# Splitting index scores, top-64 search, mask and two layer norms into finer stages of a common order, in an 8-core decoder layer

### Which function is being tuned?

```python
x = x + self_attention(layernorm(x))        # 16 heads, 4 key/value groups, sparse
x = x + cross_attention(layernorm(x), ctx)  # 16 heads of 16, 120 context rows
x = x + feed_forward(layernorm(x))          # 8 experts of 128, 2 chosen by groups

# inside self_attention: which 64 keys a query may see
s = einsum('blhd,bsd->blhs', qI, kI) + bi               # 4 index heads
I = einsum('blh,blhs->bls', wI, sigmoid(s))
_, idx = top_k(I, 64)
```

### Which lines change?

The stage of the index scores (two heads of a tile) becomes one stage for each head, a_s0.h and a_s1.h. A round of the search (both tiles' maxima, then both replacings) becomes four stages, a_m0, a_r0, a_m1 and a_r1, and the mask one stage for each tile. The norms' five first steps become five stages (a_ns, x_ns, c_ns), and the third norm c_n2, with its Newton steps, 14. A dependency between steps of one engine becomes a wait on a counter ahead of the later step, where before the engine waited right after the earlier one. Both lists are reordered; f_gt and x_xt, and several c_ stages, also change their pass. The operations and their shapes stay, except that the mask is made in two halves.

```diff
-    b_s.6~ b_m.6.1~ b_pj.0.1 b_g.2~ b_e.6~ b_o.2~ b_h.1~ a_tk.0~ b_m.7.0~ b_h.2~ b_n.6~ b_t.4.0~ b_m.7.1~ b_t.4.1~
...
+    b_n.6~ b_e.6~ b_s.6~ b_t.4.0~ a_ns.4~ a_m0.2~ b_s.7~ x_norm b_t.4.1~ b_og.0 b_e.7~ a_m1.0~ x_kv~ a_r0.2~ a_r1.0~
+    b_o.3~ a_m0.3~ a_m1.1~ a_norm~ b_g.3~ a_r0.3~ a_r1.1~ b_og.1 b_g.4~ b_n.7~ b_pj.1.0 a_m1.2~ b_o.4~ a_m0.4~
...
-    w_down~ c_l.0.1~ c_s.0.1~ f_gt~ c_s.1.0~ c_s.1.1~ f_cp~ f_rt.0~ c_re.0~ f_gu.0~ f_rt.1~ f_gv.0~ f_g2~ c_xb~
-    f_rt.2~ c_ct~ c_p.0.0~ f_rt.3~ c_e.0.1~ f_rt.4~ f_gu.1~ f_rt.5~ c_s.2.0~ f_rt.6~ c_l.1.0~ c_s.2.1~ f_rt.7~
...
-    f_hh.3~ c_ng c_q.0~ f_hh.4~ f_gu.7~ f_h.6~ f_gv.7~ c_q.1~ f_h.7~ f_cb.3~ f_hh.5~ c_w~ c_s.0.0 c_l.0.0 c_n2~
-    f_hh.6~ f_hh.7~ c_x2~ c_norm f_dn.0~ f_dn.1~ c_v~ c_x3~ c_e.0.0
+    c_ns.4~ c_s.2.0~ f_g2~ c_s.2.1~ c_s.3.0~ c_e.2.0~ f_rt.0~ c_r.0~ f_rt.1~ f_rt.2~ c_s.3.1~ f_rt.3~ f_rt.4~
+    f_gu.0~ f_rt.5~ c_ct~ f_rt.6~ c_re.0~ f_rt.7~ f_gv.0~ w_down~ f_rt.8~ c_kb.0~ c_e.2.1~ f_rt.9~ f_gu.1~ f_rt.10~
...
+    c_rb.1~ c_oh.1~ c_o.1~ f_hh.3~ f_cb.2~ f_hh.4~ f_gu.7~ f_h.6~ f_gv.7~ c_q.0~ f_cb.3~ f_h.7~ c_w~ f_hh.5~ c_n2.0~
+    c_s.0.0 c_n2.1~ c_s.0.1 f_hh.6~ c_xb c_n2.2~ c_q.1~ c_n2.3~ c_n2.4~ c_l.0.0 c_ns.2 c_n2.5~ c_v~ c_n2.6~ c_n2.7~
+    c_n2.8~ c_l.0.1 c_n2.9~ c_n2.10~ f_dn.0~ c_n2.11~ c_n2.12~ c_n2.13~ c_x2~ f_hh.7~ c_s.1.0 c_e.0.0 c_s.1.1
+    f_dn.1~ c_e.0.1 c_x3~ c_p.0.0 c_ns.3 c_e.1.0 c_l.1.0 f_gt c_e.1.1 c_norm c_l.1.1
...
-                elif kind == "a_tk":
-
-                    for t in range(T):
-                        nc.vector.max(top8[:, t, :], score[:, t, :]).then_inc(s_own["dve"], 1)
-                    for t in range(T):
-                        own[0] += 1
-
-                        dve.wait_ge(s_own["dve"], own[0])
-                        nc.vector.match_replace(score[:, t, :], top8[:, t, :], score[:, t, :], TAKEN)\
-                            .then_inc(s_own["dve"], 1)
...
+                elif kind in ("a_m0", "a_m1"):
...
+                        dve.wait_ge(struck[t], k * NTK + n)
+                    nc.vector.max(top8[:, t, :], score[:, t, :]).then_inc(topped[t], 1)
+                elif kind in ("a_r0", "a_r1"):
+                    n, = a
+                    t = int(kind == "a_r1")
+                    dve.wait_ge(topped[t], k * NTK + n + 1)
+                    nc.vector.match_replace(score[:, t, :], top8[:, t, :], score[:, t, :], TAKEN).then_inc(struck[t], 1)
...
-                    link(norm_guess(x2n, stats2, mv2, var2, nt2, rstd2))
-                    for n in range(3):
-                        link(nc.vector.scalar_tensor_tensor(nt2[:, :], rstd2[:, :], -0.5, rstd2[:, :], ALU.mult, ALU.mult))
-                        link(nc.vector.tensor_tensor(nt2[:, :], nt2[:, :], var2[:, :], ALU.mult))
-                        link(nc.vector.scalar_tensor_tensor(rstd2[:, :], nt2[:, :], 1.5, rstd2[:, :], ALU.add, ALU.mult))
+                    n, = a
...
+                        dve.wait_ge(n2_step, k * N2 + n)
+                    if n < NG:
+                        ins = norm_guess(n, x2n, stats2, mv2, var2, nt2, rstd2)
...
+                    ins.then_inc(n2_step, 1)
```

More of the change, by code:

```diff
@@ L126 @@
 NTK = KSEL // 8
+NG, N2 = 5, 14
 LATE = {"~": 1, "^": -1}
@@ L152 @@
-    b_m.6.0 x_ct w_split.7~ w_split.8~ b_n.5
+    b_n.6~ b_e.6~ b_s.6~ b_t.4.0~ a_ns.4~ a_m0.2~ b_s.7~ x_norm b_t.4.1~ b_og.0 b_e.7~ a_m1.0~ x_kv~ a_r0.2~ a_r1.0~
+    b_o.3~ a_m0.3~ a_m1.1~ a_norm~ b_g.3~ a_r0.3~ a_r1.1~ b_og.1 b_g.4~ b_n.7~ b_pj.1.0 a_m1.2~ b_o.4~ a_m0.4~
+    b_t.5.0~ b_t.5.1~ a_r1.2~ a_r0.4~ b_h.3~ b_t.6.0~ w_next.2~ a_m1.3~ b_pj.1.1 a_r1.3~ b_t.6.1~ a_m0.5~ b_qx.0
+    b_o.5~ a_r0.5~ b_h.4~ b_t.7.0~ a_m1.4~ b_kx.0 b_g.5~ a_m0.6~ a_r1.4~ a_r0.6~ b_t.7.1~ a_m1.5~ a_xn b_g.6~ b_h.5~
@@ new lines @@
+    x_q.0~ x_xn a_m0.7~ a_r1.5~ b_h.6~ x_ns.0^ b_og.2 b_g.7~ b_o.6~ a_r0.7~ a_m1.6~ b_mk.0 x_q.1~ b_o.7~ b_og.3
+    a_r1.6~ b_h.7~ w_split.0~ a_xt w_split.1~ b_m.0.0 b_s.0 x_ns.1^ a_m1.7~ b_m.0.1 b_kx.1 w_next.3~ w_split.2~
+    b_qx.1 a_r1.7~ b_w1a~ b_w1b~ b_n.0 b_mk.1 b_e.0 a_iq b_s.1 b_m.1.0 a_ik w_split.3~ b_e.1 b_m.1.1 b_pj.2.0
+    b_pj.2.1 b_m.2.0 w_split.4~ a_si.0 a_th.0.0 b_m.2.1 a_s0.0 b_s.2 b_n.1 a_s0.1 b_m.3.0 a_s0.2 b_m.3.1 a_th.0.1
+    b_t.0.0 b_n.2 a_s0.3 x_xt b_g.0 b_t.0.1 b_s.3 w_next.4~ b_pj.3.0 w_split.5~ b_e.2 x_ct b_e.3 b_o.0 b_pj.3.1
@@ L153 @@
+    w_next.0 b_qx.2 b_kx.2 a_si.1 b_w0~ w_next.1 a_ns.0 a_m0.0 b_t.1.0 b_t.1.1 a_ns.1 b_t.2.0 b_h.0 a_r0.0 x_ns.2^
+    a_th.1.0 b_m.4.0 b_n.3 b_t.2.1 b_s.4 b_m.4.1 b_kx.3 b_qx.3 a_s1.0 b_g.1 b_e.4 a_th.1.1 a_ns.2 x_ns.3^ b_o.1
+    b_m.5.0 b_s.5 x_ns.4^ w_split.6~ b_h.1 b_n.4 a_s1.1 b_vg^ b_t.3.0 a_m0.1 b_m.5.1 b_pj.0.0^ b_pj.0.1^ b_g.2
+    a_ns.3 b_e.5 b_m.6.0 b_o.2 b_n.5 b_t.3.1 b_m.6.1 w_split.7~ b_m.7.0 a_s1.2 b_h.2 b_m.7.1 a_r0.1 w_split.8~
+    a_s1.3
 """)
-assert sorted(s[2] for s in SELF_ORDER if s[0] == "a_tk") == list(range(NTK))
+assert all(sorted(s[2] for s in SELF_ORDER if s[0] == n) == list(range(NTK)) for n in ("a_m0", "a_r0", "a_m1", "a_r1"))
@@ L155 @@
 assert sum(s[0] == "b_o" for s in SELF_ORDER) == G * T
-ONCE, LAST = ("w_split", "w_down"), ("w_next", "x_norm", "x_xn", "x_ct", "x_xt", "x_kv", "x_q")
+ONCE, LAST = ("w_split", "w_down"), ("w_next", "x_norm", "x_ns", "x_xn", "x_ct", "x_xt", "x_kv", "x_q")
 AHEAD = {"a_": 1, "b_": 0, "c_": 1, "f_": 0}
-AHEAD.update(w_split=2, w_down=1, w_next=0, x_norm=0, x_xn=0, x_ct=0, x_xt=0, x_kv=0, x_q=0)
-AHEAD.update(dict.fromkeys(("a_norm", "c_ct", "c_kv", "c_kb", "c_norm", "c_xn", "c_xt", "c_q", "c_v"), 2))
+AHEAD.update(w_split=2, w_down=1, w_next=0, x_norm=0, x_ns=0, x_xn=0, x_ct=0, x_xt=0, x_kv=0, x_q=0)
@@ L165, in pipeline @@
+AHEAD.update(dict.fromkeys(("a_norm", "a_ns", "c_ns", "c_ct", "c_kv", "c_kb", "c_norm", "c_xn", "c_xt", "c_q", "c_v"), 2))
 def pipeline(order, batches):
@@ L233, in self_attention @@
         w_hi, next_hi, next_halved = sem("w_hi"), sem("next_hi"), sem("next_halved")
-        mask_made = sem("mask_made")
+        mask_made = [sem("mask_made0"), sem("mask_made1")]
+        added, topped, struck = ([sem(f"{n}{t}") for t in range(T)] for n in ("added", "topped", "struck"))
         stages = pipeline(SELF_ORDER, batches)
@@ L282, in _ @@
                 fa.wait_drained(sp, ("si", batches - 1, T - 1, j))
-            sp.wait_ge(mask_made, batches)
+            for made in mask_made:
+                sp.wait_ge(made, batches)
             sp.dma_start(both.cin[0:LC, :], ctxt[0]).then_inc(both.ctx_in, 16)
@@ L330, in _ @@
                 elif kind in ("a_norm", "x_norm"):
-                    pool.wait_ge(guess, k + 1 + (kind == "x_norm"))
+                    pool.wait_ge(guess, NG * (k + 1 + (kind == "x_norm")))
                     for n in range(3):
@@ L559, in link, with norm_guess @@
                 dve.wait_ge(s_own["dve"], own[0])
-            def norm_guess(k):
-                for t in range(T):
-                    i = nc.vector.bn_stats(stats[:, t, :], x1[:, k, t, :])
-                link(i)
-                for t in range(T):
[L566 to L576, removed]
+            def norm_guess(k, n):
+                if n == 0:
+                    for t in range(T):
+                        i = nc.vector.bn_stats(stats[:, t, :], x1[:, k, t, :])
+                elif n == 1:
+                    for t in range(T):
+                        i = nc.vector.bn_aggr(mv[:, t, :], stats[:, t, :])
+                elif n == 2:
+                    i = nc.vector.tensor_scalar(var[:, :], mv[:, :, 1], EPS, None, ALU.add)
+                elif n == 3:
+                    i = nc.vector.tensor_scalar(nt[:, :].bitcast(I32), var[:, :].bitcast(I32), 1, None,
+                                                ALU.logical_shift_right)
+                else:
+                    i = nc.vector.tensor_scalar(rstd[:, :].bitcast(I32), nt[:, :].bitcast(I32), -1.0, float(MAGIC),
+                                                ALU.mult, ALU.add)
+                i.then_inc(guess, 1)
             for s in stages:
@@ L592, in _ @@
                         nc.vector.tensor_scalar(half[:, :], cst[:, K_BI:N_K1], 0.5, None, ALU.mult).then_inc(halved, 1)
-                elif kind == "a_norm":
-                    if k:
+                elif kind in ("a_ns", "x_ns"):
+                    n, = a
+                    row, k = (0, batches) if kind == "x_ns" else (k, k)
+                    if k == 0 and n == 0:
+                        dve.wait_ge(first_in, 16)
+                    if k == 1 and n == 0:
                         dve.wait_ge(rest_in, 16)
-                        norm_guess(k)
+                    if k or n:
+                        dve.wait_ge(guess, k * NG + n)
+                    norm_guess(row, n)
                 elif kind == "w_next":
@@ L609, in _ @@
                                                 ALU.subtract).then_inc(both.next_split, 1)
-                elif kind == "x_norm":
-                    norm_guess(0)
                 elif kind in ("a_xn", "x_xn"):
@@ L689, in _ @@
```

(118 more changed lines are left out.)

### Where does the old version spend its time?

One profiled execution on the slowest core, in us unless ns is written; L12 is line 12 of the kernel. 1 busy time (PEld: TensorE's weight loads), 2 busy tenths in 40 slices (PEclk: granted clock), 3 DMA queues, 4 the chain that ended last, 5 costly groups with the idle time before them and its releaser, 6 DMA issues. The chain is left out here.

```text
span 421.1 us, 9995 instructions; the slowest of 8 cores (416.9 to 421.1 us)
## 1 busy us (share of the span) xinstructions
PE 378.7 (90%) x3096; PEld 327.1 (78%) x3096; DVE 349.8 (83%) x1427; ACT 263.3 (63%) x860; POOL 203.7 (48%) x345
## 2 busy tenths in 40 slices
PE   0767899999999999999998993976999999999897
PEld 0757888779987899878886782754989798898896
DVE  2589999997799977999898477767999999899593
ACT  2472499854798546985489763933863876395232
POOL 2027277960679616697288855522054227015114
PEclk9998999999999999999998996696999999999999
DMA  7930200020000200000200003001001001000000
GB/s 192 315 111 2 75 2 3 2 76 2 2 2 2 71 6 2 2 2 1 54 2 1 2 2 135 12 20 29 15 15 36 26 7 32 26 2 2 26 0 27
DMA packets 9852, 14.13 MB, mean 34 GB/s; under 512 B 3976, under 2 KB 7496, under 8 KB 9672
## 3 DMA queue, kind: packets, MB, share of 16 engines
q1 hardware_dynamic: 9800, 13.49, 10.9%
HBM read 11.70 MB, written 1.05 MB: 30 GB/s over the span
## 5 line engine op out<-in xcount | busy, mean ns | idle before, releaser
L374 POOL TENSOR_TENSOR s_sm<-s_sm,s_rinv 128x512 f32<-128x512 f32 x64 | 65.2, 1040 | 48.0 <-DVE s_rinv L788 46.6
L521 ACT ACTIVATE s_sm<-s_sm,s_nm 128x256 f32<-128x256 f32 x128 | 63.6, 504 | 8.4 <-DVE s_nm L779 7.8
L779 DVE CUSTOM_DVE_ANT_0 s_sm<-s_ps,s_mb 128x256 f32<-128x256 f32 x128 | 47.5, 418 | 7.6 <-PE s_ps L820 6.2
L1380 ACT ACTIVATE w_raw<-w_raw,x_nmx 128x120 f32<-128x120 f32 x128 | 48.5, 382 | 7.7 <-DVE x_nmx L1614 7.7
L1750 PE MATMUL x_ps<-x_x2th,wh 128*128 128x256 f32 (+1 forms) x136 | 40.8, 300 | 3.0 <-DVE x_x2tl L1483 3.0
L1750 PE MATMUL x_ps<-x_x2th,wl 128*128 128x256 f32 (+1 forms) x136 | 39.0, 286 | 0.0
L1750 PE MATMUL x_ps<-x_x2tl,wh 128*128 128x256 f32 (+1 forms) x136 | 38.8, 285 | 0.0
L1002 PE MATMUL s_ps<-idn,s_sm 128*128 128x128 f32 x256 | 36.9, 281 | 0.0
L535 ACT ACTIVATE s_pt<-s_ps 128x512 f32<-128x512 f32 x64 | 35.0, 594 | 2.4 <-PE s_ps L820 1.2
L820 PE MATMUL s_ps<-s_pt,s_va 128*64 128x256 f32 x256 | 35.4, 399 | 0.0
L1002 PEld LDWEIGHTS s_ps<-idn,s_sm 128*128 128x128 f32 x256 | 28.4, 142 | 8.5 <-issue 5.8
(11 more groups left out here) (228 smaller groups left out, 1294.1 us busy)
## 6 DMA issues: line engine op xcount, KB each, us to landing
w_raw<-in_w SPq DMA_DIRECT2D x8, 385.0 KB, 4.2
s_sm<-in_w SPq DMA_DIRECT2D x4, 512.0 KB, 9.7
s_pt<-in_w SPq DMA_DIRECT2D x2, 512.0 KB, 9.7
s_g1t<-in_w SPq DMA_DIRECT2D x2, 512.0 KB, 11.2
w_raw<-in_w SPq DMA_DIRECT2D x1, 1024.0 KB, 7.6
x<-in_x SPq DMA_DIRECT2D x1, 768.0 KB, 15.1
x_kbd<-front_r SPq DMA_DIRECT2D x48, 15.0 KB, 1.8
out_dram<-x_ob SPq DMA_DIRECT2D x3, 256.0 KB, 2.2
```

The source lines that it names most:

```text
L374: nc.gpsimd.tensor_tensor(two, two, rinv[:, u % DEEP, 2 * j:2 * j + 2].unsqueeze(2) .broadcast_to([P, 2, L]), ALU.mult).then_inc(pr_ready[ ...
L521: ins = nc.scalar.activation(sm[:, u % DEEP, h, :], sm[:, u % DEEP, h, :], ACT.Exp, bias=nm[:, u % DEEP, h:h + 1], scale=-1.0, accum_out=r ...
L779: ins = nc.vector.tensor_tensor_reduce(out=sm[:, u % DEEP, h, :], in0=fb.bank(s)[:, i * L:(i + 1) * L], in1=mb[:, t, :], scale=-SCALE, sca ...
L1380: ins = nc.scalar.activation(lm[:, t, h, :], lm[:, t, h, :], ACT.Exp, bias=nmx[:, t, h:h + 1], scale=-1.0, accum_out=sm[:, t, h:h + 1])
```

### What were the times without the change?

| | us |
|---|---|
| time, median of 3 runs | 421.11 (420.1 to 422.31) |
| profiled execution's own time | 422.87 |
| span of the slowest core (1) in that execution | 421.1 |
| TensorE matmul busy | 378.7 (90%) |
| VectorE busy | 349.8 (83%) |
| ScalarE busy | 263.3 (63%) |
| GpSimd busy | 203.7 (48%) |

### Did it help?

Change in run time: +4.0%.

| | before | changed |
|---|---|---|
| time, median of 4 runs each, us | 421.71 (420.1 to 462.23) | 440.64 (435.14 to 456.11) |
| profiled execution: time, span of the slowest core, us | 422.87, 421.1 | 440.19, 438.4 |

The ratio is 1.0402, with a 95% interval of 1.0223 to 1.0582: slower by 4%. The forecast was 416.6 us.

What follows compares the result with a forecast made beforehand. TensorE was taken to set the pace in both steady halves, with gains only at the hand-over: 421.1 - 3.5 - 1 - 1 + 1 = 416.6 us, range 411 to 423.

Steps and rivals of the forecast that it cites:

- both steady halves run at full clock: Middle of self attention and of cross attention with feed-forward: TensorE sets the pace, busy 48.00 of 48.00 and 44.36 of 45.00 us.
- Search, scores, mask and the self-attention norms lie in slack, so nothing comes of them.: In the steady halves VectorE has 4 to 6 us to spare, so splitting these stages finer gains nothing.
- The 4.2 us wait for the context DMA goes, -3.5 us.: At the hand-over, the second element's context transpose waits for its DMA, which would land under earlier-pass work: about -3.5 us.
- The clock recovers at the hand-over, -1 us.: With idle time gone the clock falls for less long; 4.60 us of matmuls at 0.50 would be 2.3; counted -1.
- The c_x3 wait shrinks by 1 us.: The first c_x3 waits 5.2 us for the third norm; TensorE gets the next element's logits to do before it: -1.
- The rival: Eight maxima between third-norm steps delay c_x3 2.2 us per element, 8.9 in all: 425.5 us; slower by over 0.5%: chance 0.2.
- New small waits, +1 us.: In the reordered lists, new small waits were expected to cost +1 us.

Runs made afterwards that it cites:

- the whole change on the third chip: The changed kernel, unedited, run again on a third chip beside the kernel before: 421.93 us median of 13 runs; eleven of them at ratio 1.0002.

### Why was the prediction wrong?

The forecast was 416.6 us (411 to 423), a gain of 4.5 us; the changed kernel took 440.64.

**The main cause is TensorE's granted clock.** In pairs of neighbouring cores it falls to 0.81 while TensorE is in full work: in the traces at 35.5 us for about 160 us, at about 298 us to the end, or at 403.5 us for the last 15 us. In the profiled execution the pair that fell at 35.5 us took 438.3 and 438.4 us, the six other cores 416.1 to 419.9; from 122 to 170 us the slowest core did 349 matmuls where that of the kernel before did 400. The step of the prediction that failed is that both steady halves run at full clock: it took the clock of steady work for granted at 1.00 and priced only its fall after idle time; a third level that comes in full work was in none of its terms. That it comes with the change and not with chance alone shows on one chip, where all 6 runs of the changed kernel had such pairs and none of 13 runs of the kernel before. That it does not come with the change alone shows on another, where the same changed program was free of it in 11 of 13 runs, at a ratio of 1.0002 (0.9986 to 1.0017), while none of 17 runs of the kernel before met it. The kernel before can meet it too: on a further chip one of its 24 runs did, at 464.56 us.

What sets it off is open. Filling TensorE's gap at 33 us does not do it alone (the kernel before with that edit: 1.0015, no pair low in 10 runs, on the chip on which the changed kernel always fell). The long stop of TensorE at 41 us did not bring the fall at 35.5 us, which came before it; with the norm moved up and the stop cut to 2.1 to 2.5 us all 6 runs still had low pairs, in the one that was traced from about 298 us on. With pauses of some 3.4 and 1.0 us set into the dense work ahead of that stop, 3 of 4 runs still fell. With either new list alone no run fell, 9 and 10 of them, but on a chip on which the whole change was not run; there the old self list with the new cross list fell in 2 of 10 runs once three transposes of the cross list were moved.

The Trainium skill, in "TensorE: Matmul & The Clock Gate" (section "Seeing it yourself"), names a peak-current limiter that takes a whole die to 13/16 of the clock, and calls it dependent on the data. The level agrees with the 0.81 here (13/16 is 0.8125). The reach does not: cores 0 and 1 fell to a mean of 0.899 while cores 2 and 3 of the same die stayed at 0.967 and 0.951. The measurement decides.

**The sum would have been too hopeful without it.** On the chip where the clock held in 11 of 13 runs, the change was worth nothing in these, not 4.5 us. Point by point, from one profile of each kernel with the clock up:

- *Search, scores, mask and the self-attention norms lie in slack, so nothing comes of them.* To the start of the cross logits nothing came of them, 255.0 us before and 255.4 after (medians of the eight cores). But the slack holds only in the steady middle, where TensorE is busy 48.00 of 48.00 us in both kernels. At the start, where the second element's projections wait for its norm, VectorE is on the path: with the search steps and two projections set ahead of it, TensorE stands 6.8 to 7.2 us instead of at most 1.5, and the second element begins 4.7 us later. An estimated 2.2 us of this are a single step of that norm, which took 2.38 us instead of 0.17 at a time when VectorE had no gap. The new list wins the 4.7 us back by the hand-over from self attention to the second half. With the norm moved up, TensorE began it at 41.9 us instead of 46.9 and the cross logits no earlier, at 256.1. With the order of before and only the finer stages (and the new cross list) the first half ended 2.9 us earlier (252.1 for 255.0 us) and the kernel was 0.6% faster (0.9941): so the finer stages seem to have some worth that the new self order spends, though they were not run without the new cross list.
- *The 4.2 us wait for the context DMA goes, -3.5 us.* The wait, 1.6 to 4.2 us in the eight cores, went, and little time with it: TensorE now waits 2.2 to 3.6 us for the exponentials of the first softmax and 1.3 to 1.5 us for its maxima. From the first cross logits to the input of the third norm the cores whose clock is back early took 23.3 us before and 23.4 to 23.5 after, the others 25.3 to 26.4 and 25.3, so at a like clock 0 to 1.1 us is won. This is the term of the sum that failed: a chain of ScalarE and VectorE ends just behind the DMA, and the wait moved there. That is read from the waits; the softmax was not sped up alone to test it.
- *The clock recovers at the hand-over, -1 us.* From 260 to 266 us it stands at 0.50 in six of eight cores before, and in two of eight after, and the cores above 0.50 are some 2 us earlier at the third norm's input. That the change brings this is not shown, as with the old self list and the new cross list it was again at 0.50 to 0.52 in six.
- *The c_x3 wait shrinks by 1 us.* (c_x3 are the transposes of the third norm, ahead of feed-forward.) The wait did shrink, from 5.2 to between 4.5 and 4.7 us, but mostly as TensorE now has 12 matmuls of the next logits just ahead of it instead of 6. The rival, a third norm slowed by the maxima between its steps, came at the first element: from its input to its normalising it took 5.2 us and takes 6.0 to 7.5, with eight maxima in between instead of four, and with the old cross list again 5.2 to 5.6. So of 2.2 us won by the norm's input (25.7 us behind the first cross logits before, 23.5 after) 0.4 are left at c_x3 (31.7 and 31.3, all medians of the cores). In the other three elements TensorE does not wait for that norm at c_x3, before or after, so the rival's 8.9 us for all four did not come.
- *New small waits, +1 us.* Mis-sized as a wait, as the one at the second norm alone is 6.8 to 7.2 us; but none of it is left at the hand-over.

### What carries over to other kernels?

Read the granted clock of every core before explaining a time: a busy TensorE at 0.81 looks like one at 1.00, and only the count of matmuls and the clock tell them apart. A wait that ends a fill is worth its length only if no other chain ends just behind it; ask what would be waited for next. A wait that has become shorter is no gain by itself: look whether the work behind it starts earlier, as work set between the steps of a chain that is waited for makes the chain longer. When cores fall to another clock in some runs, time both kernels on more than one chip.

### What did the runs show of the hardware?

The clock has a third level, 0.81 of full speed, that two neighbouring cores take together, in full work; two other cores of the die need not follow. In the profile of the kernel before TensorE was busy for 144.00 of 144.00 us from 74 to 218 us in all eight cores, at 1.00, so steady work alone did not bring it.

A VectorE operation on 128x2 elements took 2.38 us instead of 0.17, nearly as long as a GpSimd subtraction of 2.40 us that began just before it, and ended with it. From the timeline of the whole change on the third chip (start, duration, both in us):

```profile
33.44 2.40 POOL L316 TENSOR_TENSOR wl<-s_sm,wh 128x1024 fp32r<-128x1024 f32 x1
33.48 2.38 DVE L581 TENSOR_SCALAR rstd<-s_nt 128x2 int32<-128x2 int32 x1
35.77 0.74 DVE L728 MAX8 s_top<-front_f 128x8 f32<-128x256 f32 x2
```

It took 2.27 to 2.39 us at this place in all eight cores of every profile with the new self list, and 0.17 in all of those with the old one. It is one of the steps of the second element's norm, the one that comes late, so a finer stage put beside a long GpSimd operation can cost more than ten times its price. The Trainium skill, in "SBUF — State Buffer" (section "Terms"), says that VectorE and GpSimd share a pair of ports by a lock, held for a whole instruction. The two durations agree with that; no run here took the GpSimd operation away.
